# An attention-memory and ternary-FFN kernel on eight cores: a convolution and its sums moved into the first second-layer pass, with a wider first transfer and a larger W1 transfer

**Profiler page.** The page is one execution under the profiler, slowest core; times in us unless marked ns, Lnnn a source line. Parts: engine busy times, 40 slices in busy tenths (PEclk is TensorE's granted clock), DMA queues, the critical chain, the costliest instruction groups (busy, mean ns, idle before and its releaser), DMA issues.

```text
span 152.4 us, 1951 instructions; the slowest of 8 cores (147.8 to 152.4 us)
## 1 busy us (share of the span) xinstructions
PE 134.3 (88%) x716; PEld 68.6 (45%) x716; DVE 105.0 (69%) x208; ACT 85.1 (56%) x142; POOL 43.6 (29%) x35
## 2 busy tenths in 40 slices
PE   1009899899999994999999999999999999999990
PEld 1006599344444531244444554444444444444690
DVE  0379896997799975798999739677888759310110
ACT  3004786389977999866914968776777700000000
POOL 3005999999980000000000000000000000897000
PEclk9999999999999999599999999999999999999999
DMA  4899999999999734000000000000000000005611
GB/s 105 248 311 303 341 322 352 331 318 318 329 347 333 262 110 176 0 0 0 4 0 0 0 0 0 6 0 0 0 0 0 0 4 0 0 1 220 261 43 30
DMA packets 5387, 19.35 MB, mean 127 GB/s; under 512 B 609, under 2 KB 865, under 8 KB 4482
## 3 DMA queue, kind: packets, MB, share of 16 engines
q1 hardware_dynamic: 5378, 19.22, 38.4%
HBM read 17.12 MB, written 2.10 MB: 126 GB/s over the span
## 4 chain that ended last, share of the span: by engine, by line
PE 66%; DVE 15%; DMA 9%; ACT 7%; issue 1%; SPq 0%
PE ph L720 21%; PE po L746 14%; PE ph L733 10%; PE po L733 10%; DMA w_raw<-conv_w 5%; DMA consts_xs<-memory_rows 4%; PE ps L691 3%; DVE w_q L495 3%; PE po L819 3%; DVE bn L420 3%; DVE h_parts L507 3%; ACT w_q L317 2%; ACT h_parts L356 2%; ACT h L360 2%; DVE x L454 2%; PE ps L819 2%
## 5 line engine op out<-in xcount | busy, mean ns | idle before, releaser
L720 PE MATMUL ph<-xt_hi,w_q 128*128 128x512 f16 x128 | 48.5, 379 | 0.7 <-DVE w_q L495 0.7
L720 PE MATMUL ph<-xt_lo,w_q 128*128 128x512 f16 x128 | 48.5, 379 | 0.0
L283 POOL TENSOR_SCALAR w_q<-w_raw 128x512 f16<-128x512 f32 x16 | 32.2, 2041 | 10.8 <-DMA w_raw<-w 10.8
L289 POOL TENSOR_TENSOR x<-x,b_all 128x512 f32<-128x512 f32 x8 | 9.8, 1268 | 84.8 <-DVE b_all L657 84.8
L507 DVE TENSOR_TENSOR h_parts<-h,h_parts 128x512 f16<-128x512 f32 x32 | 22.7, 716 | 10.5 <-ACT h L360 10.5
L356 ACT ACTIVATE h_parts<-ph,b_s 128x512 f16<-128x512 f32 x32 | 22.6, 705 | 11.7 <-PE ph L720 11.7
L360 ACT ACTIVATE h<-ph,b_s 128x512 f32<-128x512 f32 x32 | 22.6, 705 | 0.0
L746 PE MATMUL po<-w_q,h_parts 128*128 128x512 f16 x96 | 21.1, 379 | 0.0
L691 PE MATMUL ps<-ident 128*128 128x256 f16 x72 | 12.3, 326 | 9.2 <-DVE x L454 9.2
L720 PEld LDWEIGHTS ph<-xt_hi,w_q 128*128 128x128 f16 x128 | 12.6, 98 | 15.8 <-issue 1.1
L720 PEld LDWEIGHTS ph<-xt_lo,w_q 128*128 128x128 f16 x128 | 12.5, 98 | 14.6
(11 more groups left out here) (75 smaller groups left out, 128.2 us busy)
## 6 DMA issues: line engine op xcount, KB each, us to landing
w_raw<-w SPq DMA_DIRECT2D x8, 512.0 KB, 14.1
w_raw<-conv_w SPq DMA_DIRECT2D x4, 1024.0 KB, 11.7
w_raw<-w SPq DMA_DIRECT2D x3, 1024.0 KB, 19.4
x<-x_rows SPq DMA_DIRECT2D x4, 512.0 KB, 15.7
out_rows<-x SPq DMA_DIRECT2D x7, 256.0 KB, 2.1
consts_xs<-memory_rows SPq DMA_DIRECT2D x3, 512.0 KB, 19.8
w_raw<-w SPq DMA_DIRECT2D x4, 256.0 KB, 15.9
consts_xs<-memory_first_rows SPq DMA_DIRECT2D x1, 528.0 KB, 4.8
```

The lines of the kernel that those rows point to most:

```text
L283: nc.gpsimd.tensor_scalar(w1_q[:, c, :], w1_raw[:, c, :], 0.0, SIGN_SIZE, ALU.is_ge, ALU.subtract).then_inc(w1_signs_made, 1)
L720: last = nc.tensor.matmul(z_bank(g, c)[:, :], w1_q[:, c, k * P:(k + 1) * P], part[:, k, :], start=(k == 0 and part is xt_hi), stop=(k == C ...
```

**Old kernel.**

| what | value |
|---|---|
| time, median of 3 | 152.44 us (152.35 to 153.09) |
| profiled execution | 154.21 us |
| its span, slowest core (core 0) | 152.4 us |
| spans of all cores | 147.8 to 152.4 us |
| TensorE busy, core 0 | 134.3 us, 88% |
| VectorE, ScalarE, GpSimd busy | 105.0, 85.1, 43.6 us |

**Reference program.**

```python
def quantize(W):
    gamma = jnp.mean(jnp.abs(W))
    return jnp.clip(jnp.round(W / (gamma + EPS)), -1.0, 1.0)

x = x + memory(ctx, layernorm(x), conv_w, conv_b)   # rows of x, or of layernorm(x) and ctx, shifted
                                                    # 19 of the rows are conv(old rows, stride 4) + conv_b
x = x + (relu(layernorm(x) @ quantize(W1).T + b1) @ quantize(W2).T + b2)
```

**Modification.** The first transfer's rows grow from 32 to 64 constants ahead of the data (4352 bytes). W1 comes in parts of 2, 2, 2, 2, 4, 1, 1, 1, 1 tiles, with 18 small matmuls between the sums instead of 30. The first W1 tile is quantised in three pieces. The transpose of the windows goes behind layer 2's c = 5, the conv matmuls behind c = 8, ScalarE's copy behind its W2 signs of tile 6, its root of group 1's first statistics from behind tile 7 to behind tile 8. VectorE takes the conv sums in the last tile's second statistics. The first three pairs of W2 signs go between the ReLUs of c = 11, 13 and 15, and layer 2 may start when h tile 14 is done instead of 16. The conv weights' loads wait for the sum of W1 and GpSimd's signs, not for the quantised tiles.

```diff
-W1_PARTS = (2, 2, 2, 2, 2, 2, 1, 1, 1, 1)
+W1_PARTS = (2, 2, 2, 2, 4, 1, 1, 1, 1)
-DVE_PARTS = ((6, 8), (3, 4))
+DVE_PARTS = ((5, 7), (3, 4))
-W1_SUM_ORDER = (0, 1, 2, 3, 4, 5, 6, 7, 8, 9)
-W1_SUM_WARM = (0, 0, 0, 8, 8, 6, 3, 3, 2, 0)
+W1_SUM_ORDER = (0, 1, 2, 3, 4, 5, 7, 6, 8)
+W1_SUM_WARM = (0, 0, 0, 12, 4, 0, 0, 2, 0)
+W1_FIRST_CUTS = ((0, 1), (1, 2), (2, CD))
+CONV_TURN_AT = 5
+CONV_AT = 8
+W2_SIDES_AFTER = (11, 13, 15)
-C_ALL = 32
+C_ALL = 64
...
-                sp.wait_ge(w1_quant, (k + 1) * RATE)
+                if k == 0:
+                    sp.wait_ge(total_ready, 1)
+                sp.wait_ge(w1_signs_made, (k + 1) * RATE)
...
-                if c == CF - 3:
+                if c in W2_SIDES_AFTER:
+                    side_w2(W2_SIDES_AFTER.index(c))
+            for c in range(len(W2_SIDES_AFTER), CF):
+                side_w2(c)
+                if c == 6:
 
                     act.wait_ge(conv_turned, 1)
                     nc.scalar.activation(conv_t[:, :, :].rearrange("p k w -> p (k w)"), ps[0][:, :],
                                          ACT.Copy).then_inc(conv_t_ready, 1)
-                if c >= CF - 2:
-                    side_w2(c - (CF - 2))
-            for c in range(2, CF):
-                side_w2(c)
-                if c == 7:
+                if c == 8:
                     root(0, T, 2 * T, 3 * T + 1)
...
-            quantise_w1(0, slice(0, DH)).then_inc(w1_half_quant, 1)
-            quantise_w1(0, slice(DH, D)).then_inc(w1_quant, 1)
+            for first, end in W1_FIRST_CUTS:
+                quantise_w1(0, slice(first * P, end * P)).then_inc(w1_first_quant, 1)
...
+                if c - 1 in W2_SIDES_AFTER:
+                    more_w2(1)
+
+            more_w2(1)
+
+            def sum_conv():
...
             for t in range(T):
+                if t == T - 1:
+                    sum_conv()
+                    after(added)
+                    dve.wait_ge(conv_summed, RATE)
...
-                more_w2(1)
+                if t < T - 1:
+                    more_w2(1)
...
-                    pe.wait_ge(h32_ready, CF)
+                    pe.wait_ge(h32_ready, CF - MM1_BANKS + MM2_BANKS)
...
             for c in range(CF):
                 layer2_first(c)
+                if c == CONV_TURN_AT:
+                    turn_conv()
+                if c == CONV_AT:
+                    conv()
```

More of the change, by code:

```diff
@@ L180, in xattn_ffn_program @@
         w2_sides_made = sem("w2_sides_made")
-        w1_half_quant = sem("w1_half_quant")
+        w1_first_quant = sem("w1_first_quant")
         w1_quant = sem("w1_quant")
@@ L588, in _ @@
                     minus_threshold(1)
[L589 to L598, removed]
+                if c - 1 in W2_SIDES_AFTER:
+                    more_w2(1)
+            more_w2(1)
+            def sum_conv():
+                dve.wait_ge(conv_done, 1)
+                dve.wait_ge(conv_bias_loaded, DMA)
+                so_far = conv_bias[COMP_AT:P, :]
+                for r in reversed(range(RATE)):
+                    if r < RATE - 1:
+                        dve.wait_ge(conv_summed, RATE - 1 - r)
+                    nc.vector.tensor_tensor(conv_sum[COMP_AT:P, :], ps[1][r * STRIP:(r + 1) * STRIP, :], so_far,
+                                            ALU.add).then_inc(conv_summed, 1)
+                    so_far = conv_sum[COMP_AT:P, :]
             for j in range(HALVES):
@@ L614, in _ @@
                 more_w2(1)
[L616 to L620, removed]
-            for t in range(T):
+            added = link(add_memory(1, T - 1))
+            for t in range(T):
+                if t == T - 1:
+                    sum_conv()
+                    after(added)
+                    dve.wait_ge(conv_summed, RATE)
+                    comp_rows = x1[COMP_AT:P, 1, T - 1, :]
+                    nc.vector.scalar_tensor_tensor(comp_rows, conv_sum[COMP_AT:P, :],
+                                                   consts[COMP_AT:P, C_COMP:C_COMP + 1], comp_rows, ALU.mult,
+                                                   ALU.add).then_inc(x1_made, 1)
                 dve.wait_ge(x1_made, T + t + 1)
@@ L709, in layer1 @@
                     pe.wait_ge(xt_ready, (g + 1) * T)
-                    if g == 0:
-                        pe.wait_ge(w1_half_quant, 1)
                 elif g == 0:
-                    pe.wait_ge(w1_quant, c + 1)
+                    pe.wait_ge(w1_quant, c)
                 for k in range(CD):
-                    if n == 0 and k == CD // 2:
-                        pe.wait_ge(w1_quant, 1)
+                    if n == 0:
+                        for piece, (first, _) in enumerate(W1_FIRST_CUTS):
+                            if first == k:
+                                pe.wait_ge(w1_first_quant, piece + 1)
                     for part in (xt_hi, xt_lo):
@@ L769, in _, with turn_conv, conv @@
                     w2_total()
[L770 to L787, removed]
+            def turn_conv():
+                pe.wait_ge(conv_norm, 1)
+                for k in range(CD):
+                    last = nc.tensor.transpose(ps[0][:, k * P:(k + 1) * P], conv_rows[:, k * P:(k + 1) * P], ident[:, :])
+                last.then_inc(conv_turned, 1)
+            def conv():
+                pe.wait_ge(conv_t_ready, 1)
+                for k in range(CD):
+                    pe.wait_ge(conv_w_loaded[k], DMA)
+                    for r in range(RATE):
+                        last = nc.tensor.matmul(ps[1][r * STRIP:(r + 1) * STRIP, :],
+                                                conv_t[:, k, r * STRIP:(r + 1) * STRIP], conv_wt[:, k * RATE + r, :],
+                                                start=(k == 0), stop=(k == CD - 1), tile_position=(0, r * STRIP))
+                last.then_inc(conv_done, 1)
             for c in range(CF):
                 layer2_first(c)
+                if c == CONV_TURN_AT:
+                    turn_conv()
+                if c == CONV_AT:
+                    conv()
                 if c == CF - 4:
```

**After the run.** New time over old: 1.052, so slower.

The changed kernel took 160.64 us (median of 4, 160.05 to 161.14) against 152.56 us (152.35 to 153.09) of the kernel before: the ratio is 1.052, 95% interval 1.047 to 1.057. The span of its profiled execution is 158.6 us (cores 156.1 to 158.6). Over all executions compared, the median core went from 149.6 us (18 executions of the kernel before) to 157.65 us (4 of the changed one), 8.05 us more; the time stood about 1.8 us above the span of the slowest core in all four of the changed kernel and in 12 of the 18, and 2.1 to 2.4 us above it in the other six. A mean granted clock under 0.995 was seen on 5 of 144 cores of the kernel before and on 32 of 32 of the changed one.

The account below looks back on a forecast made before the run. TensorE was taken to bound the kernel; on the slowest core -1.2 - 4.0 + 3.7 + 4.0 + 1.7 + 1.0 gave +5.2 us, lowered to a little less than +4 for other cores: 156.2 us, range 153.6 to 158.2.

Parts of the forecast that it names:

- The new wait before layer 2's tile 7: Layer 2, tile 7: ScalarE's conv copy delays the root VectorE needs before its join; TensorE idles 4 us on every core.
- The fall of the clock: Behind the gap before layer 2's tile 7: granted clock probably falls again, costing 1.7 us.
- The two waits at the start of layer 2: Around layer 2's first tile: early W2 signs wait for the threshold, ReLUs and joins slip; TensorE idles 2.0 and 1.7 us.
- The late sums: Group 1's end: conv sums come late, so normalising and transposing group 1 end late, about 1 us more.
- The gain from the removed conv wait: Before layer 2, slowest core: 2.2 us idle for conv weights and a slow first tile go, some 4.0 us saved.
- The front: Before layer 1: twelve fewer warm-up matmuls and a shorter first piece bring the start forward by about 1.2 us.

Follow-up runs that it names:

- the front alone: Kernel before with rows padded to 4352 bytes, W1 in nine parts, 18 small matmuls, first W1 tile in three pieces: 153.22 us, ratio 1.001.

**Why the direction was right and the size was not.**

The forecast was slower, at 156.2 us with a range to 158.2; 160.64 us was measured, against 152.56 us before. Most of the loss, 5.45 of the 8.05 us of the median core, is one wait of 4.09 us in front of layer 2's tile 7 and the fall of the clock behind it; the forecast had this wait. What it had wrong was the other side of its sum, the gain.

**The new wait before layer 2's tile 7: right, and the main cause.** It was said that ScalarE's conv copy would wait for the transpose behind tile 5 and hold the root that VectorE needs before it joins tile 7, 5.8 us of work with 1.73 us of cover, so 4 us idle on every core and probably a fall of the clock. The trace has 5.8 us and 4.09 us idle on all eight cores, and the granted clock was 0.50 behind it on core 6. With the root put ahead of the copy, and nothing else changed, the wait vanished and the kernel took 155.49 us instead of 160.64; the median core fell by 5.45 of the 8.05 us. VectorE had been without work for 5.78 us when the root came.

The Trainium skill, "Trainium Architecture — The Big Picture", section "Inside one NeuronCore", says that each engine has an instruction stream of its own and meets the others only through semaphores. The trace agrees: VectorE had its own data ready at 66.6 us and stood until 72.4 for a root that waited behind ScalarE's copy.

**The fall of the clock: right.** 1.7 us was said. With the idle time filled by small matmuls, the stretch from tile 7 to the last transposes took 19.65 us where it had taken 21.33 on six of the cores, 22.08 on core 1 and 22.42 on core 6: 1.7, 2.4 and 2.8 us after the same 4.09 us of idleness. The median core gained only 1.15 us by the filling, and the rest of the difference stays open.

The Trainium skill, "TensorE: Matmul & The Clock Gate", section "Part 1: The HAM clock gate", has two levels, 1.2 and 2.4 GHz, of which the lower follows idleness, and says that the point of transition varies between runs. The three costs after one and the same gap agree.

**The two waits at the start of layer 2: sizes nearly right, the reason not.** 2.0 and 1.7 us were said, 1.67 and 1.63 measured. The reason given, the early signs that wait 2 us for the threshold, is true of ScalarE's trace but not why TensorE idles: with the root ahead of the copy and, besides, all the signs behind the last ReLU, TensorE idled 3.30 us in one piece and the kernel took 155.95 us, against 155.49 with the early signs. So the agreement in size is in part luck. What had covered this time was the 3.6 us of conv matmuls. With the conv back between the layers these two waits were gone, though the conv itself then started 1.93 us late behind the early signs.

**The late sums: right in size, the cause read from the trace alone.** About 1 us was said; TensorE idled 1.11 us at group 1's last transposes, and in the trace VectorE's sums wait 3.19 us for the conv matmuls. No run put the sums alone back.

**The gain from the removed conv wait: the step that failed.** The forecast took 4.0 us off: 2.2 us idle and a first tile of layer 2 at low clock. Both were read from one core of one execution, whose time was 154.21 us, and were then taken off a median of 152.44 us, which lies 1.8 us below that execution. The other cores of that same trace had 1.14 to 2.33 us of idle time around layer 2's start and no fall of the clock there, and only 5 of 144 cores of the kernel before showed a low mean clock. TensorE of the kernel before in one stretch, core 0 and then core 3 (window, length, busy time and instructions, granted clock, DMA share, GB/s):

```profile
61.00:66.00 5.00, 5.00 (x20) 0.66 0.00 0
61.00:66.00 5.00, 4.26 (x23) 1.00 0.00 0
```

and core 3's matmuls that start after idle time there:

```profile
60.16 1.07 PE L784 MATMUL ps<-w_raw,conv_t 128*32 128x512 f32 x8 [1.59 <-DMA w_raw<-conv_w]
65.53 1.04 PE L733 MATMUL ph<-w_q,h_parts 128*128 128x512 f16 x4 [0.74 <-DVE w_q L501]
```

The typical gain was 1.8 us, not 4.0: idle time of 1.8 instead of 2.2 us, and nothing for the clock instead of 1.7. The sum, +5.2 us, was then shaded down to a little less than +4 for the other cores, where it should have gone up. The change between the slowest cores of the two profiled executions was 6.2 us, but between the median times 8.1.

**The front: too large as well.** 1.2 us earlier was said; the first matmul of layer 1 came 0.8 us earlier in the mean of the cores of the two profiles (26.0 us against 26.9), but only 0.3 us earlier (26.6) in the profile of the kernel with the front alone, and 26.5 to 26.8 us in the profiles of the five other experiments, all of which have this front. The front alone, on the kernel before, brought no gain: 153.22 us against 153.04; in its profile all cores waited 0.86 to 2.75 us for the conv weights.

With the terms as measured: -0.8 for the start, -1.8 for idle time that went, +8.7 for idle time that came, +1.7 for the clock, that is +7.8 beside the 8.05 us of the median core; with 0.3 for the start it is +8.3, so the rest is no larger than what the start differs between executions. After the root was moved ahead, 3.3 us at the start of layer 2 and 1.1 us at the transposes remain, against the 1.8 us of idle time that went and 0.3 us of earlier start: 2.3 us, where the median core was 2.6 us above the kernel before. How a kernel with all moves undone but the earlier weight loads would do was not measured.

**What to carry to other kernels.**

Work that one engine waits for must not stand, in the order of another engine, behind an instruction that waits for a third one: before a copy is moved, follow what comes after it in its queue. A block of matmuls between two stages may be the cover for the other engines' hand-over; moving it left the same hole in both places tried for their work. Take the base of a forecast from all cores and from the median time, and when the profiled execution is slower than the median, its slowest core may show something that the median lacks.

**What was not expected of the hardware.**

The clock fell at the start of layer 1 on some cores and not on others: 0.57 from 26 to 30 us on core 5 of the kernel with the root ahead of the copy, where core 1 of the same execution had 1.00. How busy TensorE had been just before does not tell them apart: in the 4 us before, from 22 to 26 us, it was busy 3.10 us on core 5 and 3.84 on core 1, but also 3.84 on core 0, where the clock fell too (0.60), and 2.73 on core 7, where it did not. This was seen on 7 of 56 cores in the seven profiles with the new front and on none of 8 in the profile of the kernel before; whether the fewer small matmuls are the cause is not shown. In the kernel before with the front of the change alone, 20 of 72 cores had a mean clock under 0.995, against 5 of 144 without it, and the median core was no faster. In the profile of that kernel the one such core had lost the clock at the start of layer 2, behind 2.75 us of waiting for conv weights.

Short gaps lowered the clock on some cores and not on others: after 1.91 us of idle time at group 1's transposes, in the kernel with the conv back in its old place, it fell on four of eight cores.
